# Count matrix build: bucket ends loaded by eights, and the last wide one-hot of each batch made by GpSimd

## The diff under test

The wide one-hots with index 7 in each batch of eight are made by GpSimd, in the same buffer, and counted in a semaphore of their own, for which TensorE also waits. GpSimd's other work of this stage (reads of chunk heads, marks, columns) is spread between them. ScalarE loads the bucket ends in groups of eight that begin at multiples of eight, 80 loads, where it loaded seven and six of each 13, 98 loads.

```diff
-                    for m in range(CHUNK_BLOCKS):
-                        if m >= 4:
-                            e.wait_ge(s_turn, m - 3)
+                    def read(m):
                         for k in range(pieces):
                             at = m * P + k * PIECE
                             e.dma_start(head[:, at:at + PIECE, :], bucketed_v[:, at:at + PIECE, D:D + 3]).then_inc(s_head[m % 4], 16)
+
+                    for m in range(4):
+                        read(m)
                     e.wait_ge(s_marks, 64)
-                    for n in range(2 * TILES):
-                        mark(n)
-                    for n in range(12):
-                        columns(n)
+                    e.wait_ge(s_one, 1)
+                    for b in range(BLOCKS):
+                        if b and b + 3 < CHUNK_BLOCKS:
+                            e.wait_ge(s_turn, b)
+                            read(b + 3)
+                        e.wait_ge(s_rows, b + 1)
+                        for n, at in enumerate(range(b * P, (b + 1) * P, BATCHED)):
+                            k = at + BATCHED - 1
+                            e.wait_ge(s_used, at + BATCHED)
+                            e.tensor_scalar(hot_key[:, k % AHEAD, :], from_one[:, 0:GROUP * P], key_of[:, k:k + 1],
+                                            None, op0=ALU.is_equal).then_inc(s_pool_ready, 1)
+                            if b and n % 2 == 1 and 6 * (b - 1) + n // 2 < 2 * TILES and n // 2 < 6:
+                                mark(6 * (b - 1) + n // 2)
+                            if b >= BLOCKS - 6 and n in (12, 14):
+                                columns(2 * (b - BLOCKS + 6) + (n - 12) // 2)
...
-                                for k in range(at, at + BATCHED):
+                                for k in range(at, at + BATCHED - 1):
                                     e.tensor_scalar(hot_key[:, k % AHEAD, :], from_one[:, 0:GROUP * P], key_of[:, k:k + 1],
                                                     None, op0=ALU.is_equal).then_inc(s_ready, 1)
...
-                                    e.wait_ge(s_ready, at + BANKS)
+                                    e.wait_ge(s_ready, at - at // BATCHED + BANKS - at % BATCHED // BANKS)
+                                    if at % BATCHED:
+                                        e.wait_ge(s_pool_ready, at // BATCHED + 1)
...
-                        k, g = (b + 1) % BANKS, b % GROUPS
-                        if g in (0, 7):
+                        k = (b + 1) % BANKS
+                        if b % 8 == 0:
                             _, end = nc.values_load_multi_w_load_instructions(
-                                ends_row[:, b:b + (7, GROUPS - 7)[g == 7]], engines=(ENG.Activation,), min_val=1, max_val=HITS + AHEAD,
+                                ends_row[:, b:min(b + 8, BUCKETS)], engines=(ENG.Activation,), min_val=1, max_val=HITS + AHEAD,
                                 skip_runtime_bounds_check_because=reason)
                         e.wait_ge(s_stored[k], 16 * (b // BANKS) + 16)
-                        e.wait_ge(s_used, at_least_zero(end[g % 7]))
+                        e.wait_ge(s_used, at_least_zero(end[b % 8]))
```

More of the change, by code:

```diff
@@ L846, in build_adjacency @@
             s_pick, s_found, s_rows, s_one = sem("s_picks"), sem("s_found"), sem("s_rows"), sem("s_one")
-            s_staged, s_clear = sem("s_staged"), sem("s_clear")
+            s_staged, s_clear, s_pool_ready = sem("s_staged"), sem("s_clear"), sem("s_pool_ready")
             s_look_mark, s_chunk_mark = sem("s_look_mark"), sem("s_chunk_mark")
@@ L1024, in build_adjacency @@
                     [Baton(s_pick, BLOCKS), Baton(s_rows, BLOCKS), Baton(s_staged, BUCKETS), Baton(s_cols, 4),
-                     Baton(s_one, 2), Baton(s_ready, HITS), Baton(s_used, HITS + AHEAD)])
+                     Baton(s_one, 2), Baton(s_ready, HITS - HITS // BATCHED), Baton(s_used, HITS + AHEAD)])
         build_turn, build_turned, build_found, build_stored, build_free = build_adjacency()
```

## What the kernel has to compute

```python
edge_index = jnp.stack([src, dst])
...
agg = jax.ops.segment_sum(x[src], dst, num_segments=N_NODES)      # layer 0; the same sum in layer 2
...
e = a_src[src] + a_dst[dst]                                       # layer 1, softmax over the edges of a node
...
cnt = jax.ops.segment_sum(jnp.ones((src.shape[0],), x.dtype), dst, num_segments=N_NODES)
```

## Where the time went without the edit

| what | value |
| --- | --- |
| median of three runs | 7857.8 us |
| profiled execution | 7846.96 us |
| its span | 7845.1 us |
| VectorE busy over the span | 5776.2 us (74%) |
| TensorE busy (matmul) | 5711.2 us (73%) |
| ScalarE busy | 2890.7 us (37%) |
| GpSimd busy | 2771.5 us (35%) |
| first to last count-matrix matmul | 2310.9 to 3268.4 us |

### Profiler output for the unedited kernel

One profiled execution on the slowest core, in us unless ns is written; L12 is line 12 of the kernel. 1 busy time (PEld: TensorE's weight loads), 2 busy tenths in 40 slices (PEclk: granted clock), 3 DMA queues, 4 the chain that ended last, 5 costly groups with the idle time before them and its releaser, 6 DMA issues. The chain is left out here.

```text
span 7845.1 us, 125434 instructions
## 1 busy us (share of the span) xinstructions
PE 5711.2 (73%) x34027; PEld 3835.3 (49%) x34027; DVE 5776.2 (74%) x14388; ACT 2890.7 (37%) x6390; POOL 2771.5 (35%) x2848
## 2 busy tenths in 40 slices
PE   4777777777756676667740388869999977777779
PEld 4555555555532222222220277744455566666669
DVE  6888888888869998776769999981102277777779
ACT  0222222222237778545530288850000033333312
POOL 0577777777762260000000000000000066666643
PEclk9666766556669999899975699989999999999989
DMA  3233333333347766399949766638777777777776
GB/s 112 86 104 104 104 104 104 101 104 104 104 90 174 175 176 178 118 361 412 377 172 423 296 215 215 214 110 271 246 248 253 220 194 196 201 200 201 199 154 216
DMA packets 1025359, 1498.36 MB, mean 191 GB/s; under 512 B 110297, under 2 KB 701678, under 8 KB 1011260
## 3 DMA queue, kind: packets, MB, share of 16 engines
q1 hardware_dynamic: 764484, 1183.12, 46.5%
q0 software_dynamic: 85536, 167.71, 8.2%
q10 hardware_dynamic: 174682, 139.54, 6.4%
HBM read 1070.80 MB, written 419.13 MB: 190 GB/s over the span
## 5 line engine op out<-in xcount | busy, mean ns | idle before, releaser
L798 POOL DMA_INDIRECT bucketed<-arena,wide x1563 | 1526.7, 977 | 729.6 <-issue 714.1
L2302 PE MATMUL psum<-wide,arena 128*128 x4160 | 802.1, 333 | 300.7 <-DVE arena L2353 295.0
L2215 POOL DMA_INDIRECT arena<-table,src_i x832 | 813.7, 978 | 458.7 <-PE psum L2316 281.4
L2302 PEld LDWEIGHTS psum<-wide,arena 128*128 128x128 f32 x4160 | 650.2, 204 | 441.1 <-issue 375.1
L993 PE MATMUL psum<-arena 128*128 128x512 bf16 x2304 | 656.4, 416 | 287.3 <-DVE arena L938 220.8
L686 PE MATMUL psum<-w_edge,arena 128*128 128x256 f32 x1568 | 839.0, 634 | 0.0
L2353 DVE TENSOR_SCALAR arena<-wide,tile_first 128x128 f32 x2080 | 520.9, 298 | 300.6 <-ACT psum L2254 139.3
L1759 PE MATMUL psum<-sums,arena 128*128 128x129 f32 x4802 | 602.8, 281 | 140.5 <-DVE arena L1749 140.5
L691 PE MATMUL psum<-arena 128*128 128x49 bf16 x1568 | 351.6, 224 | 471.3 <-ACT wide L715 409.6
L938 DVE TENSOR_SCALAR arena<-sums 128x512 bf16<-128x512 int16 x2304 | 671.7, 361 | 0.0
L715 ACT CAST wide<-psum 49x49 f16<-49x49 f32 x1568 | 311.0, 198 | 966.1 <-PE psum L693 801.6
(11 more groups left out here) (501 smaller groups left out, 11805.0 us busy)
## 6 DMA issues: line engine op xcount, KB each, us to landing
arena<-halved SPq DMA_DIRECT2D x441, 384.0 KB, 3.7
arena<-adjacency SPq DMA_DIRECT2D x98, 1568.0 KB, 7.8
adjacency<-wide SPq DMA_DIRECT2D x588, 256.0 KB
arena<-adjacency SPq DMA_DIRECT2D x196, 640.0 KB, 3.9
arena<-adjacency SPq DMA_DIRECT2D x111, 768.0 KB, 7.9
halved<-arena SPq DMA_DIRECT2D x147, 384.0 KB, 7.8
wide<-bucketed ACTq DMA_DIRECT2D x208, 256.0 KB
arena<-bucketed SPq DMA_DIRECT2D x416, 128.0 KB
```

The source lines that it names most:

```text
L798: e.indirect_dma_start(bucketed, bass.IndirectOffsetOnAxis(ap=places[k][0:size, c:c + 1], axis=0), rows[k][0:size, c, :], None).then_inc(s ...
L2215: e.indirect_dma_start(ring[:, k, c, :], None, table, bass.IndirectOffsetOnAxis(ap=src_i[:, chunk:chunk + 1], axis=0)).then_inc(s_got[k], 16)
L2302: e.matmul(flat[:, ds((chunk & 3) * 512 + 2048, P)], lhsT=hot[:, i % 8, :], rhs=table_in[:, ds(tile * P, P)], start=False, stop=True, skip ...
```

## Forecast, written ahead of the run

VectorE was taken to pace the count-matrix build: 0.9 us lost a batch against 0.27 saved, net 0.6 us, 175 us in all, taken as about 100 us for waits and perhaps quicker 16-bit operands; forecast 7955 us, range 7840 to 8090.

## Measured

The edit cost 0.58% of the run time.

The changed kernel takes 7903.59 us (median of four runs, 7901.81 to 7910.16), the kernel before 7857.57 us, now also of four runs. The ratio is 1.0058, with a 95% interval of 1.0045 to 1.0071: 46 us slower, a small loss but clear of the noise. The profiled executions have spans of 7902.1 and 7845.1 us.

What follows compares the result with a forecast made beforehand.

Steps and rivals of the forecast that it cites:

- The direction: Whole kernel: slower, chance 0.73, against faster 0.19 and within 0.2% 0.08.
- The step that failed: Count-matrix build: some of the loss falls into VectorE's waits, so 175 us net was taken as about 100 us.
- Its own sum: Each batch of the count-matrix build: 0.9 us lost against 0.27 saved, net 0.6 us, 175 us in all.
- the 56.6 us before the batches: Count-matrix build: VectorE was idle only 56.6 us before its batches, so it paces the stage.
- GpSimd's reads and marks fit between its comparisons: GpSimd in the count-matrix build: its marks and reads still fit between its comparisons; no size given.
- the loads of bucket ends: ScalarE's loads in the count-matrix build: 18 fewer of 98 give at most a few us.
- VectorE's own saving: Count-matrix build: one wide comparison of eight less, 0.27 us a batch, 78 us over 288 batches, nearly all on the path.

## Review

### Why the prediction was right in its direction and wrong in its size

**The main cause.** The kernel became 46 us slower because GpSimd's comparisons slow VectorE's wide ones, and VectorE then paces the build of the count matrix. This was shown with a kernel in which VectorE made all its one-hots, GpSimd made one of every eight a second time into a buffer that nobody reads, and the bucket ends were loaded the new way. It took 7958.56 us; with the new loads alone, and no comparison on GpSimd, the kernel took 7808.05 us. So 288 comparisons that nobody waits for cost 150 us: VectorE's wide comparisons took 883.1 us in place of 671.0 us.

**The direction: right, with the mechanism shown.** The prediction read from the kernel before that VectorE does eight comparisons in 3.93 us instead of 2.17 us while GpSimd computes, and inferred that moving one comparison away costs more than it spares. It gave 0.46 us of VectorE time for one us of GpSimd arithmetic and 1.9 us for GpSimd's comparison, so 0.9 us lost each. Measured: 0.75 us of longer VectorE records against 1.83 us for GpSimd's, 0.41 us per us. The Trainium skill, "SBUF — State Buffer", section "Who interferes with whom", says that GpSimd and a VectorE instruction that uses both of its port pairs contend for one shared pair, and that whichever issues second fully blocks until the first is done. The traces agree in part. In the changed kernel VectorE's wide comparisons took at most 0.35 us beside no work of GpSimd, and 456 of the 979 beside a GpSimd comparison alone took over 0.6 us. But none of these took more than 1.11 us, and the mean loss is 0.75 us for a GpSimd record of 1.83 us, not the whole of it. The longest wide comparisons, 1.58 us, stood beside GpSimd's issuing of reads. No run shows what happens at the port itself.

**The step that failed: how much of VectorE's loss its waits would take up.** The prediction worked out a net loss of 175 us and cut it by eye to about 100. The whole change lost 46 us, and GpSimd's share with the old loads 51 us. Its own sum was 0.6 us net a batch; the records give 0.75 - 0.27 = 0.48 us, 138 us over 288 batches. VectorE's waits take up half of that. The prediction counted only the 56.6 us before the batches; another 51.4 us stood before the copies of the transposed chunk heads, 18 of them before the first one-hot. In the profiled executions VectorE's busy time from its first to its last wide one-hot rose by 129 us, from 861.8 to 991.2 (overlaps counted once), and its idle time there fell by 66 us, from 89.6 to 23.8; so this stretch grew by 64 us, from 951.4 to 1015.0. Nearly all the idle time that is left is the new hold-up at the start. The stretch began 4 us later and the stages behind it took 11 us less, which gives the 57 us between these two executions; between the medians it is 46. The later blocks (128 hits each) come even a little faster than before, 51.7 us a block in blocks 11 to 17 against 52.6.

**A term that was missing: the hold-up at the start.** The prediction said that GpSimd's reads and marks fit between its comparisons. The first sixteen reads of chunk heads stand in front of the first comparison, TensorE waited 31.18 us for it, and VectorE 23.24 us. With VectorE making all eight in the first block the kernel was 21 us slower than before instead of 46. The reads are not free for VectorE either: seven wide one-hots took 4.78 us beside three of them, where they took 1.92 us alone. The kernel before had that loss too.

**A term that was wrong: the loads of bucket ends.** The prediction gave them a few us, from 24.1 us of ScalarE's idle time without a recorded releaser and from their number, 98 against 80. Alone they brought 45 us. What counts is where they begin and not how many loads there are: eight words from a multiple of eight took 0.84 us (median), eight words shifted by five 2.59 us, and as many loads so shifted made the kernel 29 us slower than before. A register load is not in ScalarE's busy time, and what it delays shows as ScalarE's wait for TensorE and VectorE's wait for TensorE. The Trainium skill, "DMA: Bandwidth & Descriptors", section "Latency and other measured facts", gives about 600 ns as the floor of such a load. The traces agree roughly, with 538 ns for the shortest of the changed kernel; the median of the old loads, 1.89 us, was three times that figure.

**And yet the loads brought nothing here.** With GpSimd's share the old loads gave 7902.77 us (ratio 1.0051 to 1.0084) and the new ones 7903.59 us (1.0045 to 1.0071). VectorE, slowed by GpSimd, has almost no idle time beyond the hold-up at the start (23.8 us in all with either loads), so a ScalarE that is ready sooner has nothing to give it. The term "a few us at most" came out right for the whole change by luck, and not by the reason that the prediction gave. VectorE's own saving was small by itself: with the new loads and the eighth one-hot made by nobody the kernel took 7788.12 us, 20 us under 7808.05, where the prediction put 78 us nearly all on the path. VectorE's waits grew from 64 to 131 us there, so without GpSimd's comparisons VectorE was not the only engine that set the pace.

**What stays open.** With GpSimd's comparisons, blocks 2 to 10 took 58.6 us each and blocks 11 to 17 took 51.7 us; without them, with the new loads, 50.3 and 49.6. In the changed kernel VectorE is busy throughout both, and the difference is in its wide comparisons (47.9 us busy a block against 41.3). The early blocks are the ones in which GpSimd issues four reads each. When the eighth one-hot was made by nobody, with the reads in the same order, the wide comparisons still took 3.1 us a block more in them (34.4 against 31.3). So about half of the difference comes with the reads alone; what brings the other half was not tried.

### What to carry to other kernels

Before work is moved from VectorE to GpSimd, look in the trace for a place where GpSimd already computes beside VectorE, and count what VectorE loses there; here 1.83 us of GpSimd work cost 0.75 us to spare 0.27 us. A change of two parts is measured in its parts: here the good one, 45 us alone, was lost when the other gave the stage a single engine that hardly waits. Register loads in a loop belong in the budget of their engine although the page does not call them busy, and where they begin matters.

### What the runs showed of the hardware that was not expected

- A register load of ScalarE took 0.84 us (median) for eight words from a multiple of eight and 2.59 us for eight words from five past one. In the kernel before, six or seven words took 1.3 to 1.4 us from multiples of four (medians, 25 loads), and from anywhere else 1.89 us for seven words and 2.17 us for six (73 loads). So where a load begins is not all: from a multiple of eight, six or seven words took 1.3 us and eight took 0.84 us. Why is not shown.
- While GpSimd issued its marks as indirect transfers, VectorE kept its pace (seven comparisons in 1.91 us beside one of them); its comparisons slowed VectorE to 2.27 us for one and 2.98 us for two, and its reads of chunk heads to 4.78 us for three.
- Of VectorE's one-hots only the wide ones were slowed. In the changed kernel the 121 narrow ones that overlapped a GpSimd comparison by more than 0.3 us took 0.68 us in the median, and so did those that overlapped none.
